# Moving scales and contexts of the old slot ahead of a slot's own two turns in a two-layer attention kernel

## The chip, the cores and the metric

The kernel runs on all eight NeuronCores of one Trainium2 chip, every core on half of one batch row's tokens (256 of 512). The metric is the device time in microseconds of the slowest core. The engines of a core are TensorE (PE: matmuls and transposes), VectorE (DVE), ScalarE (ACT), GpSimd (POOL), and SyncE, which starts the DMAs.

## The reference

Layer 0 is a decoder block: self-attention, cross-attention and an MLP, each behind a layer norm. Layer 1 is one more attention over the projected rows. Cut to what matters:

```python
def attention(q, k, v, mask):
    scores = jnp.einsum('bhqd,bhkd->bhqk', q, k) / jnp.sqrt(jnp.float32(HD))
    scores = scores * mask - 10000.0 * (1.0 - mask)
    probs = jax.nn.softmax(scores, axis=-1)
    return jnp.einsum('bhqk,bhkd->bhqd', probs, v)

x = hidden + merge(attention(q, k, v, ltor_mask)) @ w_ao + b_ao      # 16 heads of 32
x = x + merge(attention(q2, k2, v2, cross_mask)) @ w_co + b_co       # keys from encoder rows
x = x + gelu(layernorm(x) @ w1 + b1) @ w2 + b2
# layer 1: h + alpha * softmax((h wq) (c wk) / sqrt(512)) (c wv) wo
```

## The kernel before

All products of weights are made with operands split into a rounded part and a rest, in three passes each (high x high, rest x high, high x rest). The score products too; the probabilities are turned and multiplied in plain fp32.

**Slots and units.** The two 16-head attentions are worked in 16 slots: self and cross, two tiles of 128 query rows, four groups of four heads. A slot has four units u, one for each head. For a unit: TensorE makes the scores (`scores_of_four`, line 1124, all four heads of a slot together, in 32-row tiles of the array), VectorE multiplies by the mask (`apply_mask`, line 757) and adds the away term and takes the least (`add_away`, line 768), ScalarE takes the exponent and the row sums (`exponent`, line 521), TensorE turns the probabilities with four transposes (`turn`, line 1138), ScalarE copies them out of the bank (`take`, line 531). For a slot: VectorE inverts the row sums (`invert`, line 778), TensorE spreads the inverses (`turn_scales`, line 1147) and makes the contexts (`contexts`, line 1162, 32-column tiles), ScalarE copies the spread scales (`take_scales`, line 540), VectorE multiplies (`scale_contexts`, line 783), GpSimd cuts the result into high and rest (`cut_contexts`, lines 318 and 320).

**Banks.** Units with even numbers are turned into bank 4, odd ones into bank 5. Scales and contexts also stand in bank 4, so an even turn must come either ahead of the scales or behind the scaling.

**Order.** Every engine's queue is written out by hand, and each engine works in that order. Between a slot's steps TensorE works off single matmuls ("fillers", lines 1008 and 1026) from one long list (`filling`): values, cross keys, cross values, output and query projections, keys and values of the last layer. The table `GAPS` says how many fillers stand in each gap of a slot. Some groups of fillers stand for a product to which others wait: `residual`, `query_rows`, `round_keys`, `round_queries` and so on, which are written into ScalarE's and VectorE's order at fixed slots (`after_first` to `after_fourth`, `early`, `in_the_middle`, `at_the_end`).

In slot s of the program before, TensorE turns the last two units of the old slot, then the slot's own first two with fillers between, then makes scales and contexts of the old slot, then the next scores. The wait on the bank is with the first turn of the next slot (unit 2 of the old one):

```python
if s and j == (2 if s < SLOTS - 1 else 0):
    pe.wait_ge(ctx_done, s)
```

The last slot, 15, is written apart and has scales and contexts ahead of its own turns already. After the attention come the end of the cross output, the last values, the MLP with 16 hidden blocks, and layer 1.

Of the kernel before, what the change touches and what calls it, by code (L numbers as in the profile page):

```python
# [30 lines left out]
GH = P // HD  # L31
# [41 lines left out]
for at, (name, i, bank) in enumerate(ORDER):  # L73
# [15 lines left out]
SLOTS = 2 * QT * G  # L89
# [8 lines left out]

GAPS = [(0, 12, 5, 7), (1, 9, 4, 4), (1, 9, 4, 4), (1, 9, 4, 4), (1, 8, 3, 3), (1, 9, 4, 3), (1, 8, 5, 3), (1, 9, 3, 4),
        (1, 7, 2, 1), (1, 9, 4, 3), (1, 8, 4, 3), (1, 8, 3, 4), (1, 8, 4, 3), (1, 7, 3, 2), (1, 6, 3, 1)]


LIGHT = (8, 14)

HIDDEN, HID_LAG = 4, 2

# [28 lines left out]
def slot(s):  # L137

    which, rest = divmod(s, QT * G)
    t, g = divmod(rest, G)  # L140
    return which, t, g


def build(nc, a, out):
    with ExitStack() as ctx:
# [3 lines left out]
        def sem(name):  # L149
            return ctx.enter_context(nc.semaphore(name))  # L150
# [81 lines left out]
        turned, taken = sem("turned"), sem("taken")  # L232
# [218 lines left out]
        def _(act):  # L451
# [39 lines left out]
            def round_rows(n):  # L491

                l, t = NORMS[n]
                act.wait_ge(x_turned, C + n + 1)
                if l == 2:

                    act.wait_ge(made, made_upto("cross_q", t))
                act.activation(xT2[:, HI, :, tokens(t)], work_bank("rows", n).rearrange("p (c q) -> p c q", c=C), ACT.Copy)\
                    .then_inc(x_hi, 1)
# [14 lines left out]
            def exponent(u):  # L514
                s, j = divmod(u, GH)
                if j == 0 and s >= 2:

                    act.wait_ge(inv_done, s - 1)

                act.wait_ge(added, u + 1)  # L520
                act.activation(tile[:, u % TILES], tile[:, u % TILES], ACT.Exp, scale=-1.0,  # L521
                               bias=least[:, u % TILES:u % TILES + 1], accum_out=rowsum[:, s % 2, j:j + 1])\
                    .then_inc(probs, 1)

            def take(u):

                act.wait_ge(turned, u + 1)
                if u >= P_HEADS:

                    act.wait_ge(ctx_made, (u - P_HEADS) // GH + 1)  # L530
                act.activation(pT[:, u % P_HEADS], turn_bank(u).rearrange("p (k q) -> p k q", k=KT), ACT.Copy)\  # L531
                    .then_inc(taken, 1)

            def take_scales(s):

                act.wait_ge(ctx_made, s + 1)
                if s >= 2:

                    act.wait_ge(ctx_lo, s - 1)
                act.activation(scaled[:, s % 2], scale_bank, ACT.Copy).then_inc(scale_done, 1)  # L540

            def after_first(s):

                if s in (6, 10):
                    round_rows((6, 10).index(s))
# [59 lines left out]
            for s in range(SLOTS - 1):  # L605
                u = s * GH
                if s:
                    take(u - 2)
                    take(u - 1)
                exponent(u)  # L610
                after_first(s)
                exponent(u + 1)
                take(u)
                after_second(s)
                take(u + 1)
                exponent(u + 2)
                after_third(s)
                if s in LIGHT:
                    take_scales(s - 1)
                exponent(u + 3)  # L620
                if s and s not in LIGHT:
                    take_scales(s - 1)
                after_fourth(s)
            u = (SLOTS - 1) * GH
            take(u - 2)
# [49 lines left out]
        def _(dve):  # L675
# [76 lines left out]
            def apply_mask(u):  # L752
                which, t, g = slot(u // GH)
                dve.wait_ge(scores, u // GH + 1)
                if which == CROSS and g == 0:
                    dve.wait_ge(mask_in, 16 * (t + 2))
                dve.scalar_tensor_tensor(score_bank(u), score_bank(u), -float(HD) ** -0.5, mask[:, t], ALU.mult,  # L757
                                         ALU.mult).then_inc(masked, 1)

            def add_away(u):  # L760
                which, t, g = slot(u // GH)
                dve.wait_ge(masked, u + 1)
                if g == 0:
                    dve.wait_ge(away_done, QT * which + t + 1)
                if u >= TILES:

                    dve.wait_ge(turned, u - TILES + 1)
                dve.tensor_tensor_reduce(out=tile[:, u % TILES], in0=score_bank(u), in1=away[:, t], scale=1.0,  # L768
                                         scalar=3.0e38, op0=ALU.add, op1=ALU.min,
                                         accum_out=least[:, u % TILES:u % TILES + 1]).then_inc(added, 1)  # L770

            def invert(s):

                dve.wait_ge(probs, GH * (s + 1))
                if s >= 2:

                    dve.wait_ge(scale_turned, s - 1)
                dve.reciprocal(inv[:, s % 2], rowsum[:, s % 2]).then_inc(inv_done, 1)

            def scale_contexts(s):  # L780

                dve.wait_ge(scale_done, s + 1)
                dve.tensor_tensor(scaled[:, s % 2], ctx_bank, scaled[:, s % 2], ALU.mult).then_inc(ctx_done, 1)  # L783
# [105 lines left out]
            take_values(SELF, 1)  # L889
            for s in range(SLOTS - 1):  # L890
                u = s * GH
                apply_mask(u)
                apply_mask(u + 1)
                add_away(u)
                apply_mask(u + 2)
                add_away(u + 1)
                if s:
                    invert(s - 1)
                early(s)
                in_the_middle(s)  # L900
                apply_mask(u + 3)
                add_away(u + 2)
                add_away(u + 3)
                at_the_end(s)
                if s:
                    scale_contexts(s - 1)
                after_scaling(s)
            u = (SLOTS - 1) * GH
            invert(SLOTS - 2)
# [68 lines left out]
        def _(pe):  # L978
# [126 lines left out]
            def fill(count):  # L1105
                all_of(islice(rest, count))
# [21 lines left out]
            def turn(u):  # L1128
                s, j = divmod(u, GH)
                pe.wait_ge(probs, u + 1)  # L1130
                if u >= 2:

                    pe.wait_ge(taken, u - 1)
                if s and j == (2 if s < SLOTS - 1 else 0):

                    pe.wait_ge(ctx_done, s)
                for k in range(KT):
                    mm = pe.transpose(turn_bank(u)[:, k * P:(k + 1) * P], tile[:, u % TILES, k * P:(k + 1) * P],  # L1138
                                      ident[:])
                mm.then_inc(turned, 1)  # L1140

            def turn_scales(s):

                pe.wait_ge(inv_done, s + 1)
                pe.wait_ge(taken, GH * (s + 1) + (1 if s < SLOTS - 2 else -1))
                for j in range(GH):
                    mm = pe.matmul(scale_bank[j * HD:(j + 1) * HD, :], inv[:, s % 2, j:j + 1].broadcast_to([P, HD]),
                                   ident[:], start=True, stop=True)
                mm.then_inc(scale_turned, 1)

            def contexts(s):

                which, t, g = slot(s)
                pe.wait_ge(taken, GH * (s + 1))
                if t == 0 and g == 0:
                    pe.wait_ge(ready, ready_upto("self_v" if which == SELF else "cross_v", KT - 1))
                    if which == CROSS:
                        pe.wait_ge(valued, len(COPIED))
                for k in range(KT):
                    for j in range(GH):  # L1160
                        h = g * GH + j
                        mm = pe.matmul(ctx_bank[j * HD:(j + 1) * HD, :], values[which][:, k, h * HD:(h + 1) * HD],  # L1162
                                       pT[:, (GH * s + j) % P_HEADS, k, :], start=(k == 0), stop=(k == KT - 1))
                mm.then_inc(ctx_made, 1)
# [21 lines left out]
            scores_of_four(0)  # L1186
            for s in range(SLOTS - 1):
                u = s * GH
                ahead, before_third, before_fourth, after_fourth = GAPS[s]
                fill(ahead)  # L1190
                if s:
                    turn(u - 2)
                    turn(u - 1)
                fill(before_third)
                turn(u)
                fill(before_fourth)
                turn(u + 1)
                fill(after_fourth)
                if s:
                    turn_scales(s - 1)  # L1200
                    contexts(s - 1)
                scores_of_four(s + 1)
            turn(UNITS - 6)
            turn(UNITS - 5)
# [148 lines left out]
```

## Time and profile before

| | |
|---|---|
| median of 3 runs | 263.69 us (263.04 to 263.79) |
| the profiled execution | 263.5 us |
| its span, slowest core (3) | 261.7 us |
| spans of the other cores | 258.7 to 260.6 us |
| TensorE busy | 239.0 us, 91% of the span |
| VectorE / ScalarE / GpSimd busy | 177.0 / 159.0 / 126.1 us |
| attention, scores 0 to the last contexts | 40.7 to 173.7 us |
| granted TensorE clock | 1.00 (0.998 on core 3) |

TensorE's matmuls overlap in its pipeline, so a group's duration is longer than what it adds; the distance from the start of one group to the start of the next says what it costs. The stretches and timelines give both. The span begins with the core's first instruction; the device time is 1.8 us more.

### The profile page before, as it was taken

The page shows a single profiled execution, that of the slowest core. Times are in us where ns is not written, and L with a number is a line of the kernel's source. Part 1 is how long each engine was busy: PE and PEld are TensorE (multiplying, and loading weights), DVE is VectorE, ACT ScalarE, POOL GpSimd, SP SyncE. Part 2 cuts the span into 40 slices and gives each one's busy share as a digit, 9 for nine tenths or more (in the row PEclk, how much of TensorE's full clock was granted, in tenths as well). Part 3 has the DMA queues.
Part 4 walks back from the last instruction along what each step waited for, and adds up shares of the span by engine and source line. Part 5 has one row for each costly group of instructions (what it writes and reads, how often), then busy time and mean ns, then how long its engine had stood idle before and what let it go on. Part 6 is the DMA issues. An engine that isn't in the chain of part 4 may idle for free.

```text
span 261.7 us, 5396 instructions; the slowest of 8 cores (258.7 to 261.7 us)
## 1 busy us (share of the span) xinstructions
PE 239.0 (91%) x2008; PEld 192.6 (74%) x2008; DVE 177.0 (68%) x393; ACT 159.0 (61%) x348; POOL 126.1 (48%) x185
## 2 busy tenths in 40 slices
PE   0099998999999999999999999989699999999995
PEld 0087885778777767766677777768698998879795
DVE  1679708768877987689977798926594957642422
ACT  2273557678768767698676787866464445661420
POOL 1099699955158233354965721874842250070000
PEclk9999999999999999999999999999999999999999
DMA  5973898092610400104604040013076444000002
GB/s 72 341 270 103 263 270 249 18 321 38 193 40 3 163 1 3 41 3 149 122 12 163 4 162 3 0 23 141 13 250 220 164 160 160 1 3 0 0 3 80
DMA packets 6074, 27.63 MB, mean 106 GB/s; under 512 B 800, under 2 KB 1056, under 8 KB 3360
## 3 DMA queue, kind: packets, MB, share of 16 engines
q1 hardware_dynamic: 6048, 27.28, 33.7%
q8 instruction: 16, 0.26, 0.4%
q14 instruction: 10, 0.08, 0.1%
HBM read 26.76 MB, written 0.52 MB: 104 GB/s over the span
## 4 chain that ended last, share of the span: by engine, by line
PE 60%; POOL 11%; DVE 9%; DMA 7%; issue 7%; ACT 5%; SPq 0%; DVEq 0%; ACTq 0%; POOLq 0%
PE ps L1026 10%; PE ps L1008 10%; PE ps L1232 8%; POOL w L278 8%; PE ps L1243 8%; PE ps L1138 7%; DMA staged<-in_weights 4%; PE ps L1124 4%; PE ps L1162 3%; DMA xr<-in_x 3%; PE ps L1287 2%; PE ps L1298 2%; PE ps L1269 2%; ACT tile L521 2%; DVE ps L757 1%
## 5 line engine op out<-in xcount | busy, mean ns | idle before, releaser
L278 POOL TENSOR_TENSOR w<-staged,w 128x256 fp32r<-128x256 f32 x108 | 84.2, 809 | 46.2 <-ACT w L466 32.5
L521 ACT ACTIVATE tile<-tile,least 128x512 f32<-128x512 f32 x64 | 45.9, 719 | 7.2 <-DVE least L768 6.9
L531 ACT ACTIVATE pT<-ps 128x512 f32<-128x512 f32 x64 | 36.3, 593 | 22.7 <-PE ps L1138 22.5
L757 DVE SCALAR_TENSOR_TENSOR ps<-ps,mask 128x512 f32<-128x512 f32 x64 | 42.8, 691 | 3.3 <-PE ps L1124 3.2
L768 DVE CUSTOM_DVE_ANT_0 tile<-ps,away 128x512 f32<-128x512 f32 x64 | 42.5, 682 | 1.0 <-ACT away L512 1.0
L1138 PE MATMUL ps<-ident,tile 128*128 128x128 f32 x256 | 36.5, 275 | 1.9 <-ACT tile L521 1.6
L1138 PEld LDWEIGHTS ps<-ident,tile 128*128 128x128 f32 x256 | 29.3, 140 | 11.3 <-ACT tile L521 6.5
L466 ACT ACTIVATE w<-staged 128x512 fp32r<-128x512 f32 x52 | 28.5, 619 | 6.6 <-DMA staged<-in_weights 4.0
L1008 PE MATMUL ps<-enc,w 128*128 128x512 f32 x96 | 29.2, 419 | 0.0
L1026 PE MATMUL ps<-w,enc 128*128 128x512 f32 x96 | 28.8, 415 | 0.0
L1232 PEld LDWEIGHTS ps<-xT,w 128*128 128x128 f32 x192 | 24.9, 191 | 3.7 <-issue 1.8
L1232 PE MATMUL ps<-xT,w 128*128 128x256 f32 x192 | 25.5, 283 | 2.2 <-DVE xT L749 1.6
L1243 PE MATMUL ps<-w,hT 128*128 128x512 f32 x96 | 24.4, 393 | 0.0
L854 DVE TENSOR_TENSOR w<-staged,w 128x512 fp32r<-128x512 f32 x26 | 20.9, 850 | 5.0 <-ACT w L466 4.9
L318 POOL CAST queries<-scaled 128x128 fp32r<-128x128 f32 x15 | 5.3, 351 | 38.9 <-DVE scaled L783 38.9
L1026 PEld LDWEIGHTS ps<-w,enc 128*128 128x128 f32 x96 | 17.0, 189 | 4.5 <-issue 2.0
L1008 PEld LDWEIGHTS ps<-enc,w 128*128 128x128 f32 x96 | 16.5, 189 | 5.0 <-issue 1.8
L1026 PE MATMUL ps<-w,xT 128*128 128x512 f32 x72 | 19.5, 406 | 0.3 <-DVE xT L749 0.2
L1243 PEld LDWEIGHTS ps<-w,hT 128*128 128x128 f32 x96 | 17.1, 189 | 2.9
L653 ACT ACTIVATE gel<-ps,cols 128x256 f32<-128x256 f32 x16 | 7.5, 470 | 18.8 <-PE ps L1232 18.8
L1162 PE MATMUL ps<-pT,values 128*32 128x128 f32 x512 | 16.9, 273 | 0.0
L1124 PE MATMUL ps<-keys,queries 32*128 32x512 f32 x192 | 15.5, 424 | 0.8 <-issue 0.5
(101 smaller groups left out, 350.7 us busy)
## 6 DMA issues: line engine op xcount, KB each, us to landing
staged<-in_weights SPq DMA_DIRECT2D x20, 1024.0 KB, 6.1
staged<-in_enc SPq DMA_DIRECT2D x1, 1024.0 KB, 6.9
bias_out<-in_rows SPq DMA_DIRECT2D x3, 256.0 KB, 5.7
xr<-in_x SPq DMA_DIRECT2D x2, 256.0 KB, 5.4
xh<-in_x SPq DMA_DIRECT2D x2, 256.0 KB, 7.5
bias_v<-in_rows SPq DMA_DIRECT2D x2, 256.0 KB, 9.8
mask<-in_mask_self SPq DMA_DIRECT2D x1, 512.0 KB, 7.8
norm_s<-in_rows SPq DMA_DIRECT2D x2, 256.0 KB, 7.5
```

Source lines behind the costliest of these rows:

```text
L278: last = pool.tensor_tensor(block_part(n, LO)[:, c, first:first + PIECE], staged[:, n % STAGES, c, first:first + PIECE], block_part(n, HI) ...
L466: act.activation(block_part(n, HI)[:, c], staged[:, n % STAGES, c], ACT.Copy).then_inc(w_hi[n], 1)
L521: act.activation(tile[:, u % TILES], tile[:, u % TILES], ACT.Exp, scale=-1.0, bias=least[:, u % TILES:u % TILES + 1], accum_out=rowsum[:, ...
L531: act.activation(pT[:, u % P_HEADS], turn_bank(u).rearrange("p (k q) -> p k q", k=KT), ACT.Copy)\
L757: dve.scalar_tensor_tensor(score_bank(u), score_bank(u), -float(HD) ** -0.5, mask[:, t], ALU.mult, ALU.mult).then_inc(masked, 1)
L768: dve.tensor_tensor_reduce(out=tile[:, u % TILES], in0=score_bank(u), in1=away[:, t], scale=1.0, scalar=3.0e38, op0=ALU.add, op1=ALU.min, ...
L1008: mm = pe.matmul(work_bank(name, g)[:, 0:n], w[:, ring_slot(blk), hl, c, g * P:(g + 1) * P], moving[:, r, c, :], start=(i == 0), stop=(i = ...
L1026: mm = pe.matmul(work_bank(name, t), stationary(hl, c, t), w[:, ring_slot(blk), r, c, :], start=(i == 0), stop=(i == len(PIECES) - 1))
L1124: mm = pe.matmul(score_bank(j), queries[rows, g, q, tokens(t)], keys[which][rows, g, k, :], start=(n == 0), stop=(n == len(PASSES) - 1))
L1138: mm = pe.transpose(turn_bank(u)[:, k * P:(k + 1) * P], tile[:, u % TILES, k * P:(k + 1) * P], ident[:])
L1232: mm = pe.matmul(work_bank("hidden", m)[:, 0:R], w[:, ring_slot(blk), hl, c, m % G * P:(m % G + 1) * P], xT2[:, r, c, :], start=(i == 0), ...
L1243: mm = pe.matmul(mlp_bank(t), hT[:, m % HIDDEN, hl, t * P:(t + 1) * P], w[:, ring_slot(blk), r, k, :], start=(m == 0 and (hl, r) == PASSES ...
```

## The change

Scales and contexts of the old slot move, on TensorE, from behind the slot's own two turns to ahead of them; those two turns stand together with no filler between; the numbers in `GAPS` are new (five for each slot, the same sum in every slot). The wait on the bank moves from the old slot's third unit to the slot's own first. ScalarE takes the scales behind its first exponent in every slot; the list `LIGHT` goes. VectorE inverts at the head of a slot, masks all four units ahead of the scaling, and scales ahead of the `early` and `in_the_middle` work and of the last two additions.

```diff
-GAPS = [(0, 12, 5, 7), (1, 9, 4, 4), (1, 9, 4, 4), (1, 9, 4, 4), (1, 8, 3, 3), (1, 9, 4, 3), (1, 8, 5, 3), (1, 9, 3, 4),
...
-LIGHT = (8, 14)
+GAPS = [(0, 0, 16, 0, 8), (1, 4, 3, 0, 10), (1, 4, 3, 0, 10), (1, 4, 3, 0, 10), (1, 4, 3, 0, 7), (1, 4, 3, 0, 9),
...
                 exponent(u)
+                if s:
+                    take_scales(s - 1)
                 after_first(s)
...
                 after_third(s)
-                if s in LIGHT:
-                    take_scales(s - 1)
                 exponent(u + 3)
-                if s and s not in LIGHT:
-                    take_scales(s - 1)
                 after_fourth(s)
...
+                if s:
+                    invert(s - 1)
                 apply_mask(u)
                 apply_mask(u + 1)
                 add_away(u)
                 apply_mask(u + 2)
                 add_away(u + 1)
+                apply_mask(u + 3)
                 if s:
-                    invert(s - 1)
+                    scale_contexts(s - 1)
                 early(s)
                 in_the_middle(s)
-                apply_mask(u + 3)
                 add_away(u + 2)
                 add_away(u + 3)
                 at_the_end(s)
-                if s:
-                    scale_contexts(s - 1)
                 after_scaling(s)
...
-                if s and j == (2 if s < SLOTS - 1 else 0):
+                if s and j == 0:
...
-                pe.wait_ge(taken, GH * (s + 1) + (1 if s < SLOTS - 2 else -1))
+                pe.wait_ge(taken, GH * (s + 1) - 1)
...
-                ahead, before_third, before_fourth, after_fourth = GAPS[s]
+                ahead, before_contexts, before_third, before_fourth, after_fourth = GAPS[s]
                 fill(ahead)
                 if s:
                     turn(u - 2)
                     turn(u - 1)
+                    fill(before_contexts)
+                    turn_scales(s - 1)
+                    contexts(s - 1)
                 fill(before_third)
                 turn(u)
                 fill(before_fourth)
                 turn(u + 1)
                 fill(after_fourth)
-                if s:
-                    turn_scales(s - 1)
-                    contexts(s - 1)
                 scores_of_four(s + 1)
```

TensorE in slot 5, from its scores to the next, before. The last matmul of the output projection `self_out` is the last of the rows `ps<-w,queries`, ahead of the row `ps<-w,enc` between it and the third turn.

```order
L1124 MATMUL ps<-keys,queries 128x512 x12
L1026 MATMUL ps<-w,enc 128x512
L1138 MATMUL ps<-ident,tile 128x128 x8
L1026 MATMUL ps<-w,enc 128x512 x5
L1026 MATMUL ps<-w,queries 128x512 x3
L1026 MATMUL ps<-w,enc 128x512
L1138 MATMUL ps<-ident,tile 128x128 x4
L1026 MATMUL ps<-w,enc 128x512 x4
L1138 MATMUL ps<-ident,tile 128x128 x4
L1026 MATMUL ps<-w,enc 128x512 x3
L1147 MATMUL ps<-ident,inv 32x128 x4
L1162 MATMUL ps<-pT,values 32x128 x16
```

The same slot after the change (line numbers are three lower):

```order
L1121 MATMUL ps<-keys,queries 128x512 x12
L1023 MATMUL ps<-w,enc 128x512
L1135 MATMUL ps<-ident,tile 128x128 x8
L1023 MATMUL ps<-w,enc 128x512 x4
L1144 MATMUL ps<-ident,inv 32x128 x4
L1159 MATMUL ps<-pT,values 32x128 x16
L1023 MATMUL ps<-w,enc 128x512
L1023 MATMUL ps<-w,queries 128x512 x2
L1135 MATMUL ps<-ident,tile 128x128 x8
L1023 MATMUL ps<-w,queries 128x512
L1023 MATMUL ps<-w,enc 128x512 x8
L1121 MATMUL ps<-keys,queries 128x512 x12
```

Scales and contexts now stand behind the fifth filler, and the last of `self_out`'s three matmuls stands behind the pair of turns.

VectorE in slot 5, before (the two rows of line 768 are one addition: the second writes the least):

```order
L757 SCALAR_TENSOR_TENSOR ps<-ps,mask 128x512 x2
L768 ISA tile,least<-ps,away 128x512
L768 ISA least 128x1
L757 SCALAR_TENSOR_TENSOR ps<-ps,mask 128x512
L768 ISA tile,least<-ps,away 128x512
L768 ISA least 128x1
L778 RECIPROCAL inv<-rowsum 128x4
L715 TENSOR_TENSOR xr<-ps,xr 128x512
L721 BN_STATS stats<-xr 128x6
L723 BN_AGGR mv<-stats 128x2
L725 TENSOR_SCALAR std<-mv 128x1
L757 SCALAR_TENSOR_TENSOR ps<-ps,mask 128x512
```

And after the change:

```order
L775 RECIPROCAL inv<-rowsum 128x4
L754 SCALAR_TENSOR_TENSOR ps<-ps,mask 128x512 x2
L765 ISA tile,least<-ps,away 128x512
L765 ISA least 128x1
L754 SCALAR_TENSOR_TENSOR ps<-ps,mask 128x512
L765 ISA tile,least<-ps,away 128x512
L765 ISA least 128x1
L754 SCALAR_TENSOR_TENSOR ps<-ps,mask 128x512
L780 TENSOR_TENSOR scaled<-ps,scaled 128x128
L712 TENSOR_TENSOR xr<-ps,xr 128x512
L718 BN_STATS stats<-xr 128x6
L720 BN_AGGR mv<-stats 128x2
```

The inversion heads the slot, the fourth mask and the scaling stand ahead of the residual (`xr<-ps,xr`), and the last two additions follow behind the moments.

## Rows read from the trace of the kernel before

**Rows 1.** Stretches between starts of scores: span, busy us of PE, PEld, DVE, ACT, POOL.
```profile
49.46:163.12 113.66, 112.04 (x1187) 84.41 (x1186) 92.77 (x229) 85.57 (x201) 56.27 (x91) 1.00 0.27 82
81.81:89.85 8.04, 8.04 (x89) 6.27 (x86) 7.17 (x19) 5.56 (x15) 3.56 (x7) 1.00 0.36 130
99.04:107.87 8.83, 8.34 (x92) 6.52 (x89) 6.57 (x16) 6.72 (x18) 1.99 (x3) 1.00 0.11 32
114.95:123.38 8.43, 8.43 (x89) 6.07 (x85) 7.50 (x19) 7.39 (x19) 5.83 (x10) 1.00 0.23 69
```

**Rows 2.** Timeline of TensorE, slot 2: start us, duration us, engine, line, operation.
```profile
57.72 0.98 PE L1124 MATMUL ps<-keys,queries 32*128 32x512 f32 x12
58.63 0.50 PE L1008 MATMUL ps<-enc,w 128*128 128x512 f32 x1
58.97 1.03 PE L1138 MATMUL ps<-ident,tile 128*128 128x128 f32 x8
59.76 2.33 PE L1008 MATMUL ps<-enc,w 128*128 128x512 f32 x9
61.92 0.60 PE L1138 MATMUL ps<-ident,tile 128*128 128x128 f32 x4
...
63.65 1.18 PE L1008 MATMUL ps<-enc,w 128*128 128x512 f32 x4
64.75 0.42 PE L1147 MATMUL ps<-ident,inv 128*32 128x128 f32 x8
65.00 1.06 PE L1162 MATMUL ps<-pT,values 128*32 128x128 f32 x32
65.98 0.97 PE L1124 MATMUL ps<-keys,queries 32*128 32x512 f32 x12
```

**Rows 3.** Timeline of TensorE, end of slot 0.
```profile
47.66 1.87 PE L1026 MATMUL ps<-w,xT 128*128 128x512 f32 x7
49.46 0.97 PE L1124 MATMUL ps<-keys,queries 32*128 32x512 f32 x12
```

**Rows 4.** Timeline of VectorE and ScalarE, head of slot 2.
```profile
58.74 1.30 DVE L757 SCALAR_TENSOR_TENSOR ps<-ps,mask 128x512 f32<-128x512 f32 x2 [0.28 <-PE ps L1124]
...
59.60 1.09 ACT L531 ACTIVATE pT<-ps 128x512 f32<-128x512 f32 x2 [1.47 <-PE ps L1138]
...
59.95 0.68 DVE L768 CUSTOM_DVE_ANT_0 tile<-ps,away 128x512 f32<-128x512 f32 x1
...
60.73 0.73 ACT L521 ACTIVATE tile<-tile,least 128x512 f32<-128x512 f32 x1
```

**Rows 5.** Timeline of all engines in slot 15, from its contexts.
```profile
166.22 1.06 PE L1162 MATMUL ps<-pT,values 128*32 128x128 f32 x32
...
167.21 0.96 PE L1026 MATMUL ps<-w,enc 128*128 128x512 f32 x3
167.34 0.28 ACT L540 ACTIVATE scaled<-ps 128x128 f32<-128x128 f32 x1
...
167.66 0.29 DVE L783 TENSOR_TENSOR scaled<-ps,scaled 128x128 f32<-128x128 f32 x1
...
168.09 1.06 PE L1138 MATMUL ps<-ident,tile 128*128 128x128 f32 x8
```

**Rows 6.** Timeline of VectorE in slot 5, from the residual.
```profile
86.06 0.69 DVE L715 TENSOR_TENSOR xr<-ps,xr 128x512 f32<-128x512 f32 x1
...
87.80 0.69 DVE L757 SCALAR_TENSOR_TENSOR ps<-ps,mask 128x512 f32<-128x512 f32 x1
...
89.00 0.69 DVE L768 CUSTOM_DVE_ANT_0 tile<-ps,away 128x512 f32<-128x512 f32 x1
```

**Rows 7.** Timeline of ScalarE: rounding of queries (slot 7) and of two chunks (slot 8).
```profile
106.46 0.59 ACT L504 ACTIVATE queries<-ps 128x512 fp32r<-128x512 f32 x1
...
113.23 1.14 ACT L466 ACTIVATE w<-staged 128x512 fp32r<-128x512 f32 x2
```

**Rows 8.** Timeline of TensorE: the second half of the cross output.
```profile
175.72 1.69 PE L1026 MATMUL ps<-w,queries 128*128 128x512 f32 x6 [0.41 <-POOL queries L320]
```

More of the change, by code:

```diff
@@ L97 @@
 STAT_OF = [KT * 2 + 3 * (n + 1) for n in range(len(NORMS))]
-GAPS = [(0, 12, 5, 7), (1, 9, 4, 4), (1, 9, 4, 4), (1, 9, 4, 4), (1, 8, 3, 3), (1, 9, 4, 3), (1, 8, 5, 3), (1, 9, 3, 4),
-        (1, 7, 2, 1), (1, 9, 4, 3), (1, 8, 4, 3), (1, 8, 3, 4), (1, 8, 4, 3), (1, 7, 3, 2), (1, 6, 3, 1)]
-LIGHT = (8, 14)
+GAPS = [(0, 0, 16, 0, 8), (1, 4, 3, 0, 10), (1, 4, 3, 0, 10), (1, 4, 3, 0, 10), (1, 4, 3, 0, 7), (1, 4, 3, 0, 9),
+        (1, 4, 3, 0, 9), (1, 4, 3, 0, 9), (1, 4, 3, 0, 3), (1, 4, 3, 0, 9), (1, 4, 3, 0, 8), (1, 4, 3, 0, 8),
+        (1, 4, 3, 0, 8), (1, 4, 3, 0, 5), (1, 4, 3, 0, 3)]
 HIDDEN, HID_LAG = 4, 2
```

## Prediction

> **What bounds the kernel now.** I read the stretch table first. Between the scores of slot 1 and those of slot 15 (113.66 us) TensorE is busy 112.04 us; VectorE has 92.77, ScalarE 85.57 and GpSimd 56.27 [rows 1]. So the attention stage is TensorE's queue, and a change of order can gain only TensorE's few waits, or add to them. I count a slot s from the start of its scores, Q(s), to Q(s+1), name times in it as "at 3.1", and write u for its first unit.
>
> Then the timeline of slot 2, where TensorE waits for nobody [rows 2]: scores to first filler 0.90; that filler to eight transposes 0.34; the eight to the next filler 0.79; nine fillers to transposes 2.16 (0.09 and 0.23 each); four fillers to the scales 1.10; scales to contexts 0.25; contexts to scores 0.99. The whole is 8.26 with 18 fillers. At this price, a slot with n fillers costs 8.26 - 0.23 x (18 - n) (and 0.2 for a group of row transposes): over slots 1 to 14 about 109.0 us, against 113.66 measured. **All that can be gained there is 4.6 us.**
>
> **Part 1: the order on TensorE.** Nothing is added or removed but places. In the new slot: 0.90 + 0.34 + 0.79 + 1.10 + 0.25 + contexts to filler 0.99 [rows 5] + three fillers 0.78 + eight transposes 0.79 + ten fillers to scores. The last comes from slot 0, where seven fillers to scores took 1.80 [rows 3], so 0.19 beside the 0.23 of each: ten take 2.49. Sum 8.43, against 8.26: **+0.17 per slot**. Contexts cost 0.99 ahead of scores and ahead of a filler alike, so what comes in is a change from whole-array matmuls to 32-row scores. Its bounds are 0 (if slot 0's 0.19 were a wait) and 0.19; I take 0.17, for in slot 0 nothing else was late.
>
> The Trainium skill ("TensorEngine Tiling (Array Packing)", Key Properties) says that changing the tiling mode drains the engine, not just changing the tile. By that rule the old slot has three changes (scores to fillers, fillers to scales, contexts to scores) and the new one four. The trace's 0.19 in slot 0 agrees; if the rule cost nothing here, 2.4 us of my sum would go.
>
> **Part 2: a closed loop through ScalarE and VectorE.** The third turn, the slot's own first, now waits for the old slot's contexts to be scaled, as both use bank 4. Before, that wait lay a slot's head later, behind one filler. Slot 15 of before already runs this pattern: contexts 166.22, take of the scales 167.34 (0.06 after the contexts end), scaling 167.66, transposes 168.09, that is 0.14 after the scaling ends [rows 5]. In a new slot contexts start at 3.38, end at 4.44, scales are taken at 4.50, scaling runs 4.81 to 5.10, transposes may start at 5.24; TensorE arrives at 5.14. **+0.10 per slot.** VectorE is ready by then: its first mask starts 1.02 after Q, operations follow at 0.60 each [rows 4], so four masks and two additions end at about 4.7. The exponent of u+1 now runs behind the take of the scales, from 4.66; with 0.73 for itself and some 0.14 (as behind the scaling) until it is seen, it lets the fourth turn start at 5.53. TensorE is due there at 5.68: covered by 0.15, and exposed as soon as anything stands between. A plain new slot takes 8.53.
>
> **Part 3: waits in queue order.** ScalarE and VectorE work in their written order, so what decides is where a filler stands to which they wait. I went through the slots with the pitches of [rows 2, 4, 5].
> - Slot 5: VectorE's residual stands ahead of the last two addends, and needs self_out's last piece. That is filler 9 of this slot. Before, it was the ninth of the ten ahead of the third turn; now it is the first behind the pair of turns: start 5.24 + 0.79 = 6.03, done 6.53. Residual to the next operation is 1.74 [rows 6], so the third addend starts at 8.29, the fourth at 8.90, and scores follow the fourth's start by 0.85 [rows 1, 6]: 9.75 against 8.04. **+1.7.**
> - Slots 1 and 3: ScalarE's round of cross keys sits between its two takes and needs filler 12, now done at 7.2. Exponents end 1.4 into the next slot; VectorE's inversion, now the first operation of a slot, waits for them and holds the masks back by 0.45; mask and scaling come late, the third turn starts 0.32 later. Slots 2 and 4: +0.32 each.
> - Slot 8: ScalarE rounds four chunks of last_k, about 0.55 each [rows 7]. Its takes of the pair of turns can't start before 5.90 (turns at 5.24, 0.60 for four), two rounds stand between them, so exponent u+3 ends 2.6 after Q(9), then come two rounds until 3.5. Scores 9 come at 7.0 as before, but slot 9 begins with inversion at 2.65, masks 2.8 to 6.5, takes at 3.6, contexts at 4.7, scaling 6.4, third turn 6.85, and ends at 9.9 against 8.43 [rows 1]. **+1.5.**
> - Slot 7: the rounding of the turned queries comes behind exponent u+2, at 7.77 where it was at 7.42, and Q follows it by 1.41 [rows 1, 7]: 9.18 against 8.83.
> - Slot 11: likewise, 9.2 (+0.7). Slot 10: late by slot 9's normalise, as before: 9.1 (+0.1). Slot 6: 8.85 (-0.3): the early scaling frees the first turns, while the row rounding delays the fourth.
> - Slot 13: 7.5, slot 14: 7.45 (the cross residual, behind filler 12 of 13, holds the masks of 14): +0.2 each. Slot 12: 8.53 - 0.46 = 8.07.
> - Slot 0: the first turn and the second wait for exponents behind sixteen fillers instead of twelve; I estimate -0.2.
> - The end: contexts of slot 14 wait for exponents that end later in a short slot, +0.4; and GpSimd's cutting of queries, for which TensorE waited 0.41 at 175.72 [rows 8], comes 0.6 earlier as normalise no longer waits for scaling: -0.4.
>
> **The sum.** Slots 1 to 14: 8.53 + 8.85 + 8.53 + 8.16 (15 fillers, late) + 9.75 + 8.85 + 9.18 + 7.0 + 9.9 + 9.1 + 9.2 + 8.07 + 7.5 + 7.45 = 120.1, against 113.66 [rows 1]: +6.4. Slot 0 makes it +6.2. Behind the attention nothing changes. The profiled execution took 263.5 us (span 261.7), 0.2 below the median of 263.69, so I forecast 269.7.
>
> **Rivals.**
> - *Smaller loss.* Neither the mode change nor the 0.10 costs; what is left is slot 5 with 1.7, slot 9 with 1.0, slots 7 and 11 with 0.9, slots 2 and 4 with 0.3, less 0.6 in slot 6 and 0.4 at the end: +2.9, 266.4. For it: slot 0 is one instance of the mode change only. Against it: slot 15's loop shows the other wait outright.
> - *The lag feeds itself.* Slot 9's 1.5 is not worked off, since ScalarE has almost no idle time in slots 8 to 11 by then, and each late exponent holds the inversion, hence the masks of the next slot. One more us in each of slots 10, 11 and 12: 272.5. For it: VectorE's inversion first is a closed loop from slot to slot that before did not have. Against: slot 10 and 12 have few extras on ScalarE.
> - *Faster.* The change's own mechanism wins: scaling ahead of the slot's second half takes VectorE's end of slot (scaling, normalise) off the masks' start, and the 4.6 of waits go, at half the price of parts 1 and 2 (14 x 0.27 / 2 = 1.9). It decides if the residual of slot 5 and the exponents of slot 8 arrive before TensorE needs them, that is, if fillers complete at least 1.7 sooner than my count. Then 263.5 - 2.7 = 260.8. Against it: filler 9 stands behind the turns in the program itself.
> - *No change*: losses of slots 5 and 9 against gains of 3 elsewhere.
>
> **How the numbers follow.** The forecast 0.58, smaller loss 0.20, feeding lag 0.10, faster 0.07, no change 0.05. Range 265.8 to 272.3: from below the smaller loss (both unknown prices at 0) nearly to the feeding lag. Faster by over 0.3% (about what a measurement of this kernel can tell from none) 0.07, within 0.3% 0.05, slower by over 0.3% 0.88.
>
> **What would show it.** Plain slots (1, 3, 12) of 8.5 with ten fillers to scores in about 2.5; the third turns 0.14 behind scaling; scores 6 some 9.7 behind scores 5, with VectorE idle 1.4 ahead of the residual; slot 9 near 10 with masks nearly 3 us behind its scores; no wait for GpSimd at the end. I am wrong if plain slots stay at 8.26 or if slots 5 and 9 together lose under 1.5.

## Result and the profile after

| | before | after |
|---|---|---|
| median | 263.37 us (4 runs, 262.55 to 263.79) | 268.06 us (4 runs, 267.73 to 268.48) |
| ratio, 95% interval | | 1.0182 [1.016, 1.0204] |
| span of the slowest core, profiled | 261.7 us | 265.9 us |
| scores 1 to scores 15 | 113.66 us | 119.27 us |
| scores 15 to the first hidden product | 21.80 us | 21.24 us |

The changed kernel is slower by 4.7 us, where +6.2 was forecast (269.7, range 265.8 to 272.3). A second measurement of the same pair gave 1.0215 [1.0193, 1.0236].

The stretch table of the kernel after, with the stretches of [rows 1] (span, then busy us of PE, PEld, DVE, ACT and POOL):

```profile
48.66:167.93 119.27, 114.55 (x1186) 83.87 (x1185) 94.03 (x230) 84.98 (x201) 55.08 (x91) 1.00 0.24 79
82.58:92.39 9.81, 8.41 (x86) 6.16 (x85) 7.24 (x19) 5.74 (x14) 1.37 (x4) 1.00 0.33 109
101.26:110.26 9.00, 8.61 (x89) 6.39 (x89) 6.78 (x17) 6.39 (x16) 2.00 (x3) 1.00 0.10 32
117.24:126.92 9.68, 8.83 (x87) 6.07 (x86) 7.08 (x19) 8.14 (x21) 7.55 (x13) 1.00 0.20 69
```

The stage is 5.61 us longer. TensorE does the same matmuls; its idle time grew from 1.6 to 4.7 us (113.66 - 112.04, and 119.27 - 114.55), and the other 2.5 us are busy time, which contains the changes of matmul shape. Who is waited for, TensorE's waits in the kernel after:

```profile
PE ps L1135 <- ACT tile L520: 1.5, 4, 0.5
PE ps L1121 <- DVE least L765: 1.4, 1, 1.4
PE ps L1121 <- DVE queries L698: 0.8, 1, 0.8
PE ps L1005 <- POOL w L277: 0.7, 1, 0.7
PE ps L1121 <- issue: 0.4, 1, 0.4
PE ps L1135 <- DVE scaled L780: 0.4, 1, 0.4
```

The wait of 0.41 for GpSimd ahead of the cross output [rows 8] is gone. The wait of scores 12 for the queries has grown; before it was:

```profile
PE ps L1124 <- DVE queries L701: 0.3, 1, 0.3
```

New are the 1.4 of the scores of slot 6 for VectorE, the 0.4 of slot 10's third turn for the scaling, and 0.7 for GpSimd's rest of `last_k` in slot 9. That last one costs nothing by itself: where a turn waits for its exponent, it starts 0.87 behind the exponent's start (44.13 to 45.00 in slot 0), and the second turn of slot 9 needs the exponent that starts at 118.89, so it can't start before 119.76 anyway.

One plain slot (number 2) on TensorE, after, to be held against [rows 2]:

```profile
57.20 0.98 PE L1121 MATMUL ps<-keys,queries 32*128 32x512 f32 x12
58.11 0.50 PE L1005 MATMUL ps<-enc,w 128*128 128x512 f32 x1
58.45 1.03 PE L1135 MATMUL ps<-ident,tile 128*128 128x128 f32 x8
59.24 1.17 PE L1005 MATMUL ps<-enc,w 128*128 128x512 f32 x4
60.34 0.42 PE L1144 MATMUL ps<-ident,inv 128*32 128x128 f32 x8
60.58 1.06 PE L1159 MATMUL ps<-pT,values 128*32 128x128 f32 x32
61.57 0.96 PE L1005 MATMUL ps<-enc,w 128*128 128x512 f32 x3
62.65 1.06 PE L1135 MATMUL ps<-ident,tile 128*128 128x128 f32 x8
63.47 2.56 PE L1005 MATMUL ps<-enc,w 128*128 128x512 f32 x10
65.97 0.97 PE L1121 MATMUL ps<-keys,queries 32*128 32x512 f32 x12
```

Ten fillers to scores take 65.97 - 63.47 = 2.50 (2.49 was worked out). The third turn starts 62.65 - 61.57 = 1.08 behind the start of the three fillers, which need 0.78: it waits 0.30, the 0.10 of a plain slot and 0.20 more, as the masks of this slot are late. The take of the scales and the scaling ahead of it:

```profile
61.71 0.28 ACT L539 ACTIVATE scaled<-ps 128x128 f32<-128x128 f32 x1 [0.30 <-PE ps L1159]
...
62.23 0.28 DVE L780 TENSOR_TENSOR scaled<-ps,scaled 128x128 f32<-128x128 f32 x1
```

The scaling ends at 62.51 and the third turn starts 0.14 later, as in slot 15 before [rows 5].

Lengths of all slots, from the starts of scores in each trace (us). "All edits" and "best" are the last two experiments.

| slot | 1 | 2 | 3 | 4 | 5 | 6 | 7 | 8 | 9 | 10 | 11 | 12 | 13 | 14 | sum |
|---|---|---|---|---|---|---|---|---|---|---|---|---|---|---|---|
| before | 8.26 | 8.26 | 8.26 | 7.57 | 8.04 | 9.19 | 8.83 | 7.08 | 8.43 | 8.94 | 8.49 | 7.80 | 7.31 | 7.20 | 113.66 |
| forecast | 8.53 | 8.85 | 8.53 | 8.16 | 9.75 | 8.85 | 9.18 | 7.0 | 9.9 | 9.1 | 9.2 | 8.07 | 7.5 | 7.45 | 120.1 |
| after | 8.54 | 8.77 | 8.55 | 8.06 | 9.81 | 8.87 | 9.00 | 6.98 | 9.68 | 8.78 | 9.20 | 8.12 | 7.40 | 7.51 | 119.27 |
| all edits | 8.43 | 8.44 | 8.47 | 7.77 | 8.84 | 8.67 | 8.44 | 6.97 | 8.48 | 8.64 | 8.49 | 7.97 | 7.28 | 7.27 | 114.16 |
| best | 8.27 | 8.25 | 8.26 | 7.56 | 8.03 | 8.76 | 8.26 | 7.08 | 8.48 | 8.57 | 8.11 | 7.79 | 7.32 | 7.19 | 111.93 |

### The profile page after: what moved, and what is told of

Its sections match the earlier page's. It is cut to its first block, busy times and chain, and to the rows that moved or that the text cites. A ratio compares the mean times of both kernels' runs of the same rounds, so it can differ in the third digit from the quotient of the medians.

```text
span 265.9 us, 5396 instructions; the slowest of 8 cores (263.0 to 265.9 us)
## 1 busy us (share of the span) xinstructions
PE 241.5 (91%) x2008; PEld 192.2 (72%) x2008; DVE 178.8 (67%) x393; ACT 159.0 (60%) x348; POOL 124.9 (47%) x185
## 4 chain that ended last, share of the span: by engine, by line
PE 67%; DVE 9%; DMA 7%; POOL 6%; ACT 5%; issue 4%; SPq 0%; DVEq 0%; ACTq 0%; POOLq 0%
PE ps L1023 14%; PE ps L1135 10%; PE ps L1005 9%; PE ps L1229 8%; PE ps L1240 8%; POOL w L277 6%; DMA staged<-in_weights 4%; PE ps L1159 4%; PE ps L1121 4%; DMA xh<-in_x 2%; PE ps L1284 2%; PE ps L1295 2%; PE ps L1266 2%; DVE ps L754 2%; PE ps L1144 2%
## 5 line engine op out<-in xcount | busy, mean ns | idle before, releaser
L530 ACT ACTIVATE pT<-ps 128x512 f32<-128x512 f32 x64 | 35.6, 596 | 20.2 <-PE ps L1135 20.0
L1135 PE MATMUL ps<-ident,tile 128*128 128x128 f32 x256 | 34.7, 276 | 2.4 <-ACT tile L520 1.5
L1135 PEld LDWEIGHTS ps<-ident,tile 128*128 128x128 f32 x256 | 28.4, 140 | 10.9 <-issue 5.5
L1023 PEld LDWEIGHTS ps<-w,xT 128*128 128x128 f32 x72 | 13.1, 188 | 3.9 <-issue 1.1
```

What stands on the lines that cost most here:

```text
L1023: mm = pe.matmul(work_bank(name, t), stationary(hl, c, t), w[:, ring_slot(blk), r, c, :], start=(i == 0), stop=(i == len(PIECES) - 1))
```

## Experiments

The theory: (A) one more change between matmul shapes in each slot; (B) the third turn waits for the scaling of bank 4; (C) single waits in queue order: self_out's last matmul in slot 5, ScalarE's roundings in slots 1, 3 and 8, the turned queries in 7 and 11. The rival for A and B: 0.19 and 0.10 are what the trace shows, but no cost of the order. The rival for C: VectorE's new order, with the inversion first and the residual ahead of two additions, is what costs. Kernels are compared with the kernel before on the same chip; the four from "cross keys rounded later" to "rounding alone, in the kernel before" ran on one that granted a clock of 0.96 to 0.98 over the whole run (1.00 in the attention stretches), where the kernel before took 266.20 us, so they are compared by ratio and by slot.

**A. One more change of shape, put into the kernel before.**

```diff
-                fill(after_fourth)
+                fill(after_fourth - 1 if s else after_fourth)
                 if s:
                     turn_scales(s - 1)
                     contexts(s - 1)
+                    fill(1)
```

> The kernel before, with one filler of each slot moved from ahead of the scales to between contexts and scores; nothing else moves, and the matmuls are the same. Theory (TensorE pays for one more change between whole-array matmuls and 32-row tiles): +0.17 us in each slot where TensorE does not wait for something else (slots 1 to 4, 12 and 13 surely; in 5, 7 and 11 the scores wait for VectorE anyway), some 1.6 us in all, about 265.0 us, and four slots of the timeline at 8.43 instead of 8.26. Rival (the 0.19 read at the end of slot 0 was a wait): no change, 263.4 us, slots of 8.26.

Measured: ratio 1.0061 [1.0038, 1.0085], +1.6 us. TensorE in slot 2 of this kernel:

```profile
61.27 1.18 PE L1008 MATMUL ps<-enc,w 128*128 128x512 f32 x4
62.28 0.60 PE L1138 MATMUL ps<-ident,tile 128*128 128x128 f32 x4
62.64 0.95 PE L1008 MATMUL ps<-enc,w 128*128 128x512 f32 x3
63.52 0.43 PE L1147 MATMUL ps<-ident,inv 128*32 128x128 f32 x8
63.76 1.06 PE L1162 MATMUL ps<-pT,values 128*32 128x128 f32 x32
64.75 0.51 PE L1008 MATMUL ps<-enc,w 128*128 128x512 f32 x1
65.18 0.97 PE L1124 MATMUL ps<-keys,queries 32*128 32x512 f32 x12
```

Contexts to filler 0.99, as contexts to scores before; filler to scores 0.43, where a filler among fillers takes 0.23. The slot is 65.18 - 56.72 = 8.46. Slots 1 to 4 are longer by 0.20 to 0.22, slot 12 by 0.22, slot 13 by 0.21, and the fourteen together by 1.79; behind them 0.43 comes back (21.80 to 21.37), as the trace shows no wait for GpSimd ahead of the cross output's second half. Slot 5, where no loss was expected, is longer by 0.18; slots 7 and 11 are not (-0.01 and -0.11). Nothing but the place of one matmul differs, so A is shown, at 0.20 rather than 0.17.

**B. One filler more ahead of the pair of turns**, in all slots but 5 (`(1, 4, 3, 0, 10)` becomes `(1, 4, 4, 0, 9)`, and so on).

> The changed kernel, with one filler moved from behind to ahead of the pair of turns in all slots but 5. Theory (the third turn arrives 0.10 us too early and waits for the scaling, since both stand in bank 4): the wait goes, plain slots take 8.43 instead of 8.54, some nine slots x 0.10 = 0.9 less, but takes and exponents come 0.13 later in slots 8 and 14, which gives 0.2 back: 267.4 us. Rival (what looks like a wait of 0.10 is what transposes cost behind few fillers): no gain, plain slots stay at 8.54, 268.1 to 268.5 us.

Measured: 1.0166 [1.0148, 1.0183], 267.42 us. Plain slots went from 8.54 to 8.45, slot 12 from 8.12 to 7.98. B is shown at 0.09. More came back than that: slots 2, 4 and 6 fell by 0.23, 0.22 and 0.24, since the later arrival also covers late masks and late exponents there, and slot 14 by 0.22. Slot 7 paid 0.13 back. The fourteen slots are 1.37 shorter; by the ratios the time fell by 0.4 (against 1.0182) or 1.3 (against 1.0215), so the ratios can't say how much of it reached the total.

**C1. Slot 5 alone**: its entry becomes `(1, 4, 4, 0, 8)`.

> The changed kernel, with one filler of slot 5 moved from behind the pair of turns to ahead of it, so that the last matmul of self_out stands ahead of them. Theory (VectorE's residual waits for that matmul, and the scores of slot 6 for VectorE): the matmul is done at about 5.57 after the scores of slot 5 instead of 6.53, residual 5.6, third addition 7.34, scores 6 at 8.8 instead of 9.81: -1.0 us, 267.1 us. Rival (slot 5 is late for VectorE's own amount of work, with the residual ahead of the additions whatever the filler): less than 0.3 us gained, 267.9.

Measured: 1.0156 [1.014, 1.0171], 267.01 us; slot 5 8.83 instead of 9.81, none of the other thirteen slots moved by over 0.04. VectorE's residual, the third addition and the scores, in the kernel after:

```profile
89.23 0.69 DVE L712 TENSOR_TENSOR xr<-ps,xr 128x512 f32<-128x512 f32 x1 [1.55 <-PE ps L1023]
...
91.03 0.69 DVE L765 CUSTOM_DVE_ANT_0 tile<-ps,away 128x512 f32<-128x512 f32 x1
...
92.39 0.97 PE L1121 MATMUL ps<-keys,queries 32*128 32x512 f32 x12 [1.41 <-DVE least L765]
```

and with the filler ahead:

```profile
88.35 0.69 DVE L710 TENSOR_TENSOR xr<-ps,xr 128x512 f32<-128x512 f32 x1 [0.56 <-PE ps L1021]
...
90.14 0.69 DVE L763 CUSTOM_DVE_ANT_0 tile<-ps,away 128x512 f32<-128x512 f32 x1
...
91.51 0.97 PE L1119 MATMUL ps<-keys,queries 32*128 32x512 f32 x12 [0.56 <-DVE least L763]
```

VectorE sat idle 1.55 ahead of the residual, then 0.56; TensorE's wait behind it fell from 1.41 to 0.56, and the slot by 0.98. It is the filler's place. The rival is not empty: the 0.56 that is left fits the residual's place ahead of two additions, which was not tried by itself.

**C2. ScalarE's chunks in slot 8.**

```diff
                 exponent(u)
+                if s == 8:
+                    round_chunk("last_k", 0)
...
                 exponent(u + 1)
+                if s == 8:
+                    round_chunk("last_k", 1)
...
-                elif s == 8:
-                    round_chunk("last_k", 0)
-                    round_chunk("last_k", 1)
                 elif s == 12:
```

> The changed kernel, with ScalarE's two roundings that stand between the takes of slot 8 moved ahead: one behind the first exponent, where ScalarE waits for the contexts, one behind the second, where it waits for the turn. Theory (slot 9 is long since ScalarE is 1.0 us late out of slot 8): exponents of slot 8 end about 1.1 us earlier, TensorE's wait of 0.73 for GpSimd goes, slot 9 takes 8.6 instead of 9.68 us: -1.0 us, 267.1 us. Rival (slot 9 is long for VectorE's residual ahead of two additions, whatever ScalarE does): slot 9 stays above 9.4, 267.9 us.

Measured: 1.0143 [1.0128, 1.0158], 266.90 us, slot 9 8.64 instead of 9.68. The inversion and the contexts of slot 9, in the kernel after (scores at 117.24):

```profile
119.73 0.18 DVE L775 RECIPROCAL inv<-rowsum 128x4 f32<-128x4 f32 x1 [2.55 <-ACT tile L520]
...
121.92 1.06 PE L1159 MATMUL ps<-pT,values 128*32 128x128 f32 x32
```

and with the chunks moved (scores at 117.05):

```profile
118.51 0.18 DVE L776 RECIPROCAL inv<-rowsum 128x4 f32<-128x4 f32 x1 [1.51 <-ACT tile L520]
...
120.54 1.08 PE L1160 MATMUL ps<-pT,values 128*32 128x128 f32 x32
```

The inversion runs 1.46 behind the scores instead of 2.49, contexts 3.49 instead of 4.68. Same work on ScalarE, 1.04 us less: slot 9 was late for where two roundings stood. Not all of it came by the exponents. GpSimd's rest of these chunks (117.37 to 120.18 in the kernel after) also held back its cutting of the old contexts until 120.96, and a filler of `self_out` that reads them started at 121.01, 0.84 behind two fillers that need 0.46. The edit mends both ways at once; what each is worth was not tried by itself.

**C3. Cross keys rounded later**: `round_keys("cross_k", ...)` of slots 1 and 3 goes from `after_second` to `after_third`.

> The changed kernel, with ScalarE's rounding of cross keys 0 and 3 (slots 1 and 3) moved from between the two takes to behind exponent u+2; they wait for filler 12 of their slot. Theory (the wait for that filler makes the exponents late, the inversion at the head of the next slot waits for them and holds the masks): slots 2 and 4 fall from 8.77 and 8.06 to the plain 8.54 and 7.85, together -0.45 us; 267.6 us. Rival (slots 2 and 4 are long for their own roundings and values): no change in either.

Measured: slots 2 and 4 fell to 8.55 and 7.87, as expected to 0.02. The ratio, 1.0204 [1.018, 1.0228], can't show 0.4 us.

**C4. The inversion behind two masks.**

```diff
-                if s:
-                    invert(s - 1)
                 apply_mask(u)
                 apply_mask(u + 1)
+                if s:
+                    invert(s - 1)
```

> The changed kernel, with the inversion of the row sums behind the first two masks of the slot instead of ahead of them, still ahead of the scales' products. Theory (only where exponents end late does the inversion hold the masks): slots 2 and 4 fall to 8.54 and 7.85, slot 9 gains only about 0.3 (9.4), as ScalarE's takes and so contexts are late there all the same; -0.8 us together, 267.3 us. Rival (slot 9's loss is VectorE's inversion at the head of the slot): slot 9 falls by 1.2 to about 8.5, 266.4 us.

Measured: 1.018 [1.0156, 1.0203]; slots 2 and 4 fell to 8.52 and 7.87, slot 9 only to 9.61. So the inversion at the head of a slot is the link by which late exponents reach the masks of slots 2 and 4 (either end of the link mends them, C3 or C4), and it is nearly harmless in slot 9, where takes and contexts are late by themselves. The rival's 1.2 there falls; so does my 0.3, it was 0.07.

**C5. The turned queries.**

```diff
-                if s in (7, 11):
-                    round_queries(0 if s == 7 else 1)
-                elif s in (9, 10):
+                if s in (9, 10):
...
-                yield from islice(fourth, 5)
+                yield from islice(fourth, 2)
                 turn_queries(0)
...
-                yield from islice(third, 5)
+                yield from islice(third, 1)
                 turn_queries(1)
...
                 take(u + 1)
+                if s in (7, 11):
+                    round_queries(0 if s == 7 else 1)
                 exponent(u + 2)
```

> The changed kernel, with the turned queries' four transposes right behind the pair of turns in slots 7 and 11 (three and four fillers earlier), and ScalarE's rounding of them ahead of exponent u+2 instead of behind it. Theory (scores 8 and 12 wait for transposes, rounding, rest, in that chain): rounding starts 7.0 after the scores instead of 7.6 and 7.8, the next scores come when TensorE is ready: slot 7 8.5 instead of 9.00, slot 11 8.4 instead of 9.20: -1.3 us, 266.8 us. Rival (the slots are long for ScalarE's total work, in whatever order): both within 0.2 of what they were.

Measured: 1.0141 [1.0123, 1.0159]; slots 7 and 11 8.53 and 8.36 instead of 9.00 and 9.20, as expected. Turn and rounding moved together, so their shares are not separated in this order. The stretches of slots 7 and 11 show TensorE without a gap:

```profile
102.61:111.14 8.53, 8.53 (x89) 6.41 (x88) 6.69 (x16) 6.01 (x15) 2.00 (x3) 1.00 0.10 34
136.57:144.93 8.36, 8.36 (x89) 6.26 (x89) 7.48 (x17) 6.13 (x16) 6.47 (x11) 1.00 0.37 123
```

**The rounding alone, in the kernel before** (ScalarE's three lines of C5 only).

> The kernel before, with only ScalarE's rounding of the turned queries (slots 7 and 11) moved ahead of exponent u+2. Theory (the same chain sets the scores of 8 and 12 in the kernel before, from the rounding on): rounding starts about 0.7 earlier, slots 7 and 11 fall from 8.83 and 8.49 to about 8.25 and 8.1: -0.9 us, 262.4 us, faster than both kernels. Rival (exponents that come 0.5 later cost it again in slots 8 and 12): no change, 263.4 us.

Measured: 0.9972 [0.9959, 0.9984], 265.65 against 266.20 us, -0.7 by the ratio where -0.9 was expected; slots 7 and 11 8.27 and 8.09 instead of 8.83 and 8.49, slots 8 and 12 as they were (7.07, 7.79).

**The kernel after once more.**

> The changed kernel as it is, for a comparison on the same chip: 1.018 times the kernel before by every theory, with the same intervals between scores as in the first trace within 0.05 us.

Measured: 1.0215 [1.0193, 1.0236]. All fourteen lengths within 0.02 us of the first trace's, sum 119.28. The ratio lies 0.3% higher.

**All edits of C1 to C5 and B at once.**

> The changed kernel with all single edits at once: the fourth filler ahead of the pair of turns in every slot, slot 5's included, the roundings of cross keys and of last_k's chunks moved, the inversion behind two masks, the queries' turn and rounding moved. Theory (the order pays 0.2 us per slot for one more change between matmul shapes and for nothing else that can't be mended): plain slots 8.45, slot 5 8.8, 9 8.6, 7 and 11 8.5 and 8.4, the fourteen slots 114.4 us against 113.7 of before, the tail 0.5 shorter: 1.001 of before. Rival (the pair of turns and early scaling cost more than their parts): above 1.006.

Measured: 1.0007 [0.9997, 1.0017], 263.37 us. Its stretches: scores 1 to 15, slot 5, slot 9.

```profile
48.94:163.10 114.16, 112.78 (x1186) 84.89 (x1186) 93.25 (x230) 84.33 (x200) 56.71 (x92) 1.00 0.27 82
82.05:90.89 8.84, 8.30 (x87) 6.24 (x87) 7.13 (x19) 5.98 (x15) 1.48 (x4) 1.00 0.37 120
114.97:123.45 8.48, 8.46 (x86) 6.21 (x86) 7.08 (x19) 7.02 (x18) 5.27 (x10) 1.00 0.29 96
```

The new order with its queue waits mended is as fast as the old one as it stood: plain slots stay 0.17 to 0.21 longer (A) and slot 5 stays 0.80 longer, which slots 6, 7 and 10 (0.52, 0.39 and 0.30), slot 8 (0.11) and the tail, scores 15 to the first hidden product (0.32), give back. The comparison favours the new order, since it has the earlier rounding of the queries, which makes the old order faster too (0.9972): against an old order with that rounding, the new one is still behind, by some 0.35% (1.0007 and 0.9972) and by 1.5 us in the fourteen slots (114.16 and 112.65).

**Best: the kernel before, with two lines moved.**

```diff
                 take(u + 1)
+                if s in (7, 11):
+                    round_queries(0 if s == 7 else 1)
                 exponent(u + 2)
...
                     centre(0)
+                    normalise(0)
...
                     centre(1)
+                    normalise(1)
...
                     centre(2)
+                    normalise(2)
...
-                after_scaling(s)
```

> The kernel before, with the rounding of the turned queries ahead of exponent u+2 and normalise right behind centring, ahead of the scaling, in slots 5, 9 and 14. Theory (in before the masks of slots 6 and 10 start late, since normalise stands behind a scaling that waits for the contexts): slots 6 and 10 lose about 0.4 and 0.3 of 9.19 and 8.94, slot 7 and 11 are 8.27 and 8.09, and GpSimd's last chain starts 0.8 earlier, so TensorE's wait of 0.41 for it goes: -1.0 - 0.7 - 0.4 us, 0.992 of before. Rival (normalise ahead delays the scaling, and with it the first turns, as much as it helps the masks): 0.996, as with the first edit alone.

Measured: 0.9916 [0.9902, 0.993], 260.90 against 263.27 us: faster than both kernels. Its stretches of the fourteen slots, of slot 6 and of slot 11:

```profile
49.08:161.01 111.93, 111.26 (x1185) 84.43 (x1184) 93.03 (x230) 85.55 (x201) 56.70 (x92) 1.00 0.27 84
89.45:98.21 8.76, 8.52 (x93) 6.38 (x89) 7.08 (x17) 6.85 (x18) 1.99 (x3) 1.00 0.01 3
130.60:138.71 8.11, 8.11 (x92) 6.31 (x88) 7.16 (x17) 6.32 (x15) 4.73 (x8) 1.00 0.07 14
```

Slots 6 and 10 fell by 0.43 and 0.37 and the tail from 21.80 to 21.05: what the change gained by taking normalise off the scaling is to be had without moving the contexts.

## Why the prediction came out as it did

The direction and the mechanisms held; the size was too large, +6.2 against +4.7 in the medians and +5.05 between scores 1 and the first hidden product (5.61 - 0.56).

- **What bounds.** TensorE's queue: right. A shift of one filler moved the time, and VectorE's and ScalarE's busy times did not matter by themselves.
- **Part 1 (+0.17 per slot).** Right in kind, a little low: A measured 0.20 with nothing else changed. The value had been read from a single place, the end of slot 0 [rows 3]; no wait hid there.
- **Part 2 (+0.10 per slot).** Right: 0.09 by B. The plain slot was worked out as 8.53 and took 8.54. Slot 15 of the kernel before, which already ran the new pattern [rows 5], had given both latencies of the loop.
- **Slot 5 (+1.7).** Right: 9.81 for 9.75, and C1 shows the cause.
- **Slots 2 and 4 (+0.32 each on top of the plain slot).** Cause right (C3, C4), size 0.22 and 0.19 by C3. The masks' lag reaches the third turn with 0.1 less than I carried over.
- **Slot 9 (+1.5).** Cause right (C2), size +1.25. The inversion came 2.49 behind the scores and not 2.65; two roundings took 1.04 (116.67 to 117.71) and the second take 0.48 from its start to the exponent behind it, less than I added.
- **Slot 10 (+0.1) was wrong in sign:** 8.78, so -0.16. The prediction kept the old slot's lateness, "as before", and added to it. The masks did start late, 1.90 behind the scores (1.80 before), but two of TensorE's waits in the old slot 10 are gone, 0.15 for an exponent and 0.17 for the turned rows (`xT`), and the 0.40 for the scaling in the waits above came in their place.
- **Slot 6 (-0.3)** was -0.32, but the reason given, that the first turns are freed, is the smaller part: the first pair starts 1.25 behind the scores instead of 1.43, the masks 1.42 instead of 1.85, as normalise no longer stands behind a late scaling. In *best* the masks start at 1.42 too, the pair even later (1.65), and the slot is 0.43 shorter.
- **Slot 7 (+0.35)** was +0.17, **slot 11 (+0.7)** was +0.71; C5 shows the chain. **Slots 13 and 14** were +0.09 and +0.31 for +0.2 each.
- **The end (+0.4 - 0.4 = 0) was mis-sized, the largest miss:** it gained 0.56. In the kernel after the cross output runs through:

```profile
178.62 3.04 PE L1023 MATMUL ps<-w,queries 128*128 128x512 f32 x12
181.50 5.62 PE L1023 MATMUL ps<-w,enc 128*128 128x512 f32 x24
```

Twelve matmuls take 2.88 here. Before, the second six started at 175.72 [rows 8], the first six at 173.66, and the next group at 177.25: 3.59, so the wait cost 0.71 and not the 0.41 that the view prints as idle, since matmul records are longer than what they add. The late exponents of slot 14 cost 0.15 in place of 0.4.
- **Slot 0 (-0.2)** stays open. Its length was 7.65 to 8.77 us over the traces of the old order and 7.49 to 8.74 over those of the new, and scores 1 started anywhere from 48.2 to 50.5: the first loads decide much of that. In the kernel after, ScalarE waited 1.17 us for a load of weights and rounded it from 40.44 on, inside slot 0, ahead of the exponents for which both turns then waited (0.23 and 0.55); in C2's trace the same four roundings started at 36.59, ahead of the slot, and slot 0 took 7.51. What the order alone does to it can't be read from these traces.

So 0.8 of the excess lies in the sum of the slots, mostly 9, 10 and 7, and 0.6 in the end. Of the rivals, *feeding lag* fell: the masks of slot 9 started 2.59 behind its scores, those of slot 10 only 1.90, and slots 10 and 12 took 8.78 and 8.12. (One us in each of three slots would have made it 272.7, not 272.5.) *Smaller loss* is as near in time as the forecast (266.4 and 269.7, against 268.06), so the total alone would not have told them apart; its premise, that A and B cost nothing, is refuted by the slots. *Faster* was right that taking normalise off the scaling frees slot 6, 10 and the end; that part is worth 0.37 to 0.75 in each place and could not pay for the rest. Between them, A and B cost about 14 x 0.28 less what the waiting slots swallow; the edits of C give back some 3.8 us.

The Trainium skill's rule ("TensorEngine Tiling (Array Packing)", Key Properties), that a change of tiling mode drains the engine, agrees with A: +0.20 for one change more, with equal matmuls. That the drain is the mechanism was not tried separately.

## What to carry to other kernels

When an order is written out by hand, list for every consumer on another engine the exact matmul it waits for, and see on which side of a moved block that matmul falls: one filler behind a pair of transposes instead of ahead of it cost 1.0 us. Moving a block between others also moves the number of changes of matmul shape; here each cost 0.20 us in a slot of 8.3. And a wait that one wishes to remove may be freed by moving the small operation that waits (normalise, together with the rounding of the queries -0.8%, of which the rounding alone is 0.3) rather than the large block that it waits for (+1.8%).

## What the runs showed that was not expected

- Twelve matmuls with a wait in their middle took 3.59 us and without it 2.88: it cost 0.71, where the trace marks 0.41 of idle time.
- Slots whose order is the same repeat between executions, chips and cores within 0.03 us in most cases and 0.05 in all (8.54, 8.56, 8.56, 8.55 for the same slot 1), while medians of whole runs in the same study differ by 0.3% (1.0182 and 1.0215 for the same pair), 0.9 us, against the 1.37 us that B took from its slots. For edits inside a stage, the distances between its own marks tell more than the total.
- One filler between contexts and scores cost the same in a slot of 15 fillers (0.21, 7.57 to 7.78) as in one of 18 (0.22 and 0.20, 8.26 to 8.48 and 8.46).
